# Two projection stages: lanes shuffled instead of second products, roots and reciprocals by token, and feed forward weights prepared elsewhere

## The edit

Both projection stages use another norm: the squares are multiplied as stationary tiles with a single column, so that the variance stands by token on the partitions (128x4), root and reciprocal work on that, and a product of a matrix of ones with diagonals spreads it to all channels. The rotated partner comes from a shuffle of lanes on VectorE. In the second layer lengths, clip and reciprocal are taken by token and head (128x4x20), widened by GpSimd and turned back by a product with the identity; this part runs one batch late. The first layer's projection stage ends with the Hadamard product of W2, the first attention's GpSimd stream holds the butterflies and splits (its loop is unrolled), and the feed forward starts without them.

```diff
+    def pe_mean(self, pe, b):
+        wait(pe, self.s_centred if self.deep > 1 else self.s_scaled, b)
+        for c in range(DT):
+            mm = pe.matmul(self.ps_mean[:, :], self.k.mean_of[:, :], self.k.x[:, c, batch(b)],
+                           start=(c == 0), stop=(c == DT - 1))
+        mm.then_inc(self.s_mean, 1)
+    def dve_centre(self, dve, b):
+        dve.wait_ge(self.s_mean, b + 1)
+        wait(dve, self.s_squared, b - self.deep + 1)
+        wait(dve, self.s_h, b - self.deep + 1)
+        mean2 = self.ps_mean[:, :].rearrange("p (o n) -> p o n", o=1).broadcast_to([P, DT, S])
+        dve.tensor_tensor(self.xc[b % self.deep][:, :, :], self.k.x[:, :, batch(b)], mean2,
+                          ALU.subtract).then_inc(self.s_centred, 1)
...
+    def pe_var(self, pe, b):
+        pe.wait_ge(self.s_squared, b + 1)
+        wait(pe, self.s_std, b)
+        for q in range(QT):
+            for c in range(DT):
+                mm = pe.matmul(self.ps_var[:, q:q + 1], self.sq[b % self.deep][:, c, q * P:(q + 1) * P], self.k.mean_of[:, 0:1],
+                               start=(c == 0), stop=(c == DT - 1))
+        mm.then_inc(self.s_var, 1)
+    def act_std(self, act, b):
+        act.wait_ge(self.s_var, b + 1)
+        wait(act, self.s_rstd, b)
+        act.activation(self.std[:, :], self.ps_var[:, :], ACT.Sqrt,
+                       bias=self.k.eps[:, 0:1]).then_inc(self.s_std, 1)
+    def dve_diag(self, dve, b):
+        dve.wait_ge(self.s_std, b + 1)
+        dve.reciprocal(self.rstd[:, :], self.std[:, :]).then_inc(self.s_rstd, 1)
+        dve.wait_ge(self.s_rstd, b + 1)
+        wait(dve, self.s_wide, b)
+        eye = self.k.ident[:, :].rearrange("p (o n) -> p o n", o=1).broadcast_to([P, QT, P])
+        rstd = self.rstd[:, :].rearrange("p (q o) -> p q o", o=1).broadcast_to([P, QT, P])
+        dve.tensor_tensor(self.diag[:, :, :], eye, rstd, ALU.mult).then_inc(self.s_diag, 1)
+    def pe_wide(self, pe, b):
+        pe.wait_ge(self.s_diag, b + 1)
+        if self.deep > 1:
+            wait(pe, self.s_scaled, b)
+        else:
+            pe.wait_ge(self.s_centred, b + 1)
+        pe.matmul(self.ps_wide[:, :], self.ones[:, :], self.diag[:, :, :].rearrange("p q n -> p (q n)"),
+                  start=True, stop=True).then_inc(self.s_wide, 1)
+    def dve_scale(self, dve, b):
+        dve.wait_ge(self.s_wide, b + 1)
+        rstd2 = self.ps_wide[:, :].rearrange("p (o n) -> p o n", o=1).broadcast_to([P, DT, S])
+        xc = self.xc[b % self.deep]
+        dve.tensor_tensor(xc[:, :, :], xc[:, :, :], rstd2, ALU.mult).then_inc(self.s_scaled, 1)
+        dve.wait_ge(self.s_scaled, b + 1)
+        for c in range(DT):
+            last = dve.tensor_scalar(self.out(b, c), xc[:, c, :],
+                                     self.k.mod_of(self.l, self.scale, c, b),
+                                     self.k.mod_of(self.l, self.shift, c, b), ALU.mult, ALU.add)
+        last.then_inc(self.s_h, 1)
...
+        HALF_TURN = [i // L.HD * L.HD + (i + L.HD // 2) % L.HD for i in range(32)]
+        rot = [[sb(pre + f"rot{t}_{w}", [P, S]) for t in range(ROT)] for w in range(2)]
...
-                    for dst, w, m in ((ps_x[t % 2], wq if t < DT else wkv, M), (ps_r[t % 2], wqr if t < DT else wkr, MR)):
-                        for c in range(DT):
-                            lhs = w[:, c, t * P:(t + 1) * P] if t < DT else w[:, c, :]
-                            mm = pe.matmul(dst[0:m, :], lhs, h[:, c, batch(b)],
-                                           start=(c == 0), stop=(c == DT - 1))
+                    for c in range(DT):
+                        lhs = wq[:, c, t * P:(t + 1) * P] if t < DT else wkv[:, c, :]
+                        mm = pe.matmul(ps_x[t][:, :], lhs, h[b % 2][:, c, :], start=(c == 0), stop=(c == DT - 1))
...
-                    pe.matmul(ps_n[:, :], head_sum[t // DT][0:r, :], sq[t][0:r, :],
-                              start=True, stop=True).then_inc(s_sum, 1)
...
+                    for q in range(QT):
+                        mm = pe.matmul(ps_s[:, q, :], sq[t][0:r, q * P:(q + 1) * P], by_head[t][0:r, :],
+                                       start=(t == 0 and q == 0), stop=(t == ROT - 1 and q == QT - 1))
+                    mm.then_inc(s_sum, 1)
+                def spread(b, t):
+                    r = rows[t]
+                    pe.wait_ge(s_uscale, ROT * b + t + 1)
+                    wait(pe, s_unit, ROT * b + t)
+                    for q in range(QT):
+                        mm = pe.matmul(ps_n[0:r, q * P:(q + 1) * P], scale[t][:, q, :], k.ident[:, :], start=True, stop=True)
+                    mm.then_inc(s_spread, 1)
...
+                    for n in range(FT // 2):
+                        wait(pe, s_w2h, n)
+                        pe.matmul(ps_f[:, :], k.hadamard[:, :], k.w2[0][:, 2 * n:2 * n + 2, :].rearrange("p f d -> p (f d)"),
+                                  start=True, stop=True).then_inc(s_had, 1)
...
-                    dve.tensor_tensor(rot[t][0:r, :], ps_x[t % 2][0:r, :], cos[t // DT][0:r, :], ALU.mult)
-                    dve.tensor_tensor(rot_sin[t][0:r, :], ps_r[t % 2][0:r, :], sin[t // DT][0:r, :],
-                                      ALU.mult).then_inc(s_free, 1)
-                    dve.wait_ge(s_free, n + 3)
-                    dve.tensor_tensor(rot[t][0:r, :], rot[t][0:r, :], rot_sin[t][0:r, :],
-                                      ALU.add).then_inc(s_rot, 1)
+                    wait(dve, s_rest, n + 1 - 2 * ROT)
+                    dve.stream_shuffle(swapped[t][0:r, :], ps_x[t][0:r, :], HALF_TURN).then_inc(s_swap, 1)
+                    dve.tensor_tensor(x[0:r, :], ps_x[t][0:r, :], cos[t // DT][0:r, :], ALU.mult).then_inc(s_free, 1)
+                    dve.wait_ge(s_swap, n + 1)
+                    dve.tensor_tensor(swapped[t][0:r, :], swapped[t][0:r, :], sin[t // DT][0:r, :], ALU.mult).then_inc(s_sin, 1)
+                    dve.wait_ge(s_free, n + 1)
+                    dve.wait_ge(s_sin, n + 1)
+                    dve.tensor_tensor(x[0:r, :], x[0:r, :], swapped[t][0:r, :], ALU.add).then_inc(s_rot, 1)
+                def invert(b):
+                    dve.wait_ge(s_len, b + 1)
+                    dve.tensor_scalar(clipped[:, :, :], length[:, :, :], 1e-12, None, ALU.max).then_inc(s_clip, 1)
+                    dve.wait_ge(s_clip, b + 1)
+                    wait(dve, s_uscale, ROT * b)
+                    dve.reciprocal(inverse[:, :, :], clipped[:, :, :]).then_inc(s_inv, 1)
                 def to_unit(b, t):
-                    n, r = ROT * b + t, rows[t]
-                    dve.wait_ge(s_len, n + 2)
-                    dve.tensor_scalar(length[t][0:r, :], length[t][0:r, :], 1e-12, None,
-                                      ALU.max).then_inc(s_clip, 1)
-                    dve.wait_ge(s_clip, n + 1)
-                    dve.reciprocal(rot_sin[t][0:r, :], length[t][0:r, :]).then_inc(s_inv, 1)
-                    dve.wait_ge(s_inv, n + 1)
-                    if t < DT:
-                        last = dve.scalar_tensor_tensor(out=rot[t][0:r, :], in0=rot[t][0:r, :],
-                                                        scalar=temp[0:r, t:t + 1], in1=rot_sin[t][0:r, :],
-                                                        op0=ALU.mult, op1=ALU.mult)
-                    else:
-                        last = dve.tensor_tensor(rot[t][0:r, :], rot[t][0:r, :], rot_sin[t][0:r, :], ALU.mult)
-                    last.then_inc(s_unit, 1)
...
+                    n, r, x = ROT * b + t, rows[t], rot[b % 2][t]
+                    dve.wait_ge(s_spread, n + 1)
+                    dve.tensor_tensor(x[0:r, :], x[0:r, :], ps_n[0:r, :], ALU.mult).then_inc(s_unit, 1)
                 norm.dve_centre(dve, 0)
-                norm.dve_finish(dve, 0)
...
+                def root(b):
+                    act.wait_ge(s_sum, ROT * b + ROT)
+                    wait(act, s_clip, b)
+                    act.activation(length[:, :, :], ps_s[:, :, :], ACT.Sqrt).then_inc(s_len, 1)
...
+                def widen(b, t):
+                    n, first = rows[t] // L.HD, (0, P // L.HD, L.H)[t]
+                    pool.wait_ge(s_inv, b + 1)
+                    wait(pool, s_spread, ROT * (b - 1) + t + 1)
+                    by_row = [x[:, :, first:first + n].rearrange("p q (n o) -> p q n o", o=1).broadcast_to([P, QT, n, L.HD])
+                              for x in (inverse, temp)]
+                    pool.tensor_tensor(scale[t][:, :, :].rearrange("p q (n d) -> p q n d", d=L.HD), by_row[0], by_row[1],
+                                       ALU.mult).then_inc(s_uscale, 1)
...
+                def fly(n, t):
+                    step, op = (1, 2, 4)[n], (ALU.add, ALU.subtract)[t]
+                    src, dst = (w.rearrange("p (a t s) d -> p a t (s d)", t=2, s=step)
+                                for w in (k.w2[(n + 1) % 2][:, :, :], k.w2[n % 2][:, :, :]))
+                    wait(pool, s_fly, 2 * n)
```

(219 more changed lines are left out.)

226 lines of the change are left out of this document (103 added, 123 removed).

## What the kernel has to compute

```python
h = _layernorm(x, axis=-1) * (1 + ca) + sa
x = x + ga * _L0_attn_ref(h, Wq, Wk, Wv, Wo)      # 32 heads of 8, 8 key heads, full softmax
h = _layernorm(x, axis=-1) * (1 + cb) + sb
x = x + gb * _L0_ffn_ref(h, W1, W2, W3)           # (fwht(silu(h W1) * (h W3))) W2
h = _layernorm(x, axis=-1) * (1 + ca) + sa
x = x + ga * _L1_attn_ref(h, Wq, Wkv, Wo, qk_temp)  # 16 heads of 16, 4 key heads, window of 32
h = _layernorm(x, axis=-1) * (1 + cb) + sb
x = x + gb * _L1_ffn_ref(h, ...)                  # top 2 of 8 experts, and a shared one
...
def _rotate_half(x):
    return jnp.concatenate([-x[..., d:], x[..., :d]], axis=-1)
def _apply_rope(x, cos, sin):
    return x * cos + _rotate_half(x) * sin
...
# second layer alone, after the rotation:
q = q / jnp.linalg.norm(q, axis=-1, keepdims=True).clip(1e-12) * qk_temp[None]
k = k / jnp.linalg.norm(k, axis=-1, keepdims=True).clip(1e-12)
```

## Where the time went without the edit

| what | value |
|---|---|
| median of 3 runs | 2853.96 us |
| profiled execution | 2852.51 us, span 2850.5 us |
| VectorE / PE / ScalarE / GpSimd busy | 63% / 82% / 44% / 29% of the span |
| from 35 to 185 us, most of the first layer's projections: PE / VectorE / GpSimd busy | 124.82 / 106.76 / 53.29 us of 150 |
| first layer's attention, GpSimd busy from 185 to 980 us | 89.93 us of 795 |
| GpSimd subtraction of a whole feed forward weight, 128x2048 | 9.95 us for two, 4.49 us for the third |
| second layer's projections, first centring to last centring | 1292.00 to 1490.41 us |

### Profiler output for the unedited kernel

One profiled execution on the slowest core, in us unless ns is written; L12 is line 12 of the kernel. 1 busy time (PEld: TensorE's weight loads), 2 busy tenths in 40 slices (PEclk: granted clock), 3 DMA queues, 4 the chain that ended last, 5 costly groups with the idle time before them and its releaser, 6 DMA issues. The chain is left out here.

```text
span 2850.5 us, 42906 instructions
## 1 busy us (share of the span) xinstructions
PE 2345.6 (82%) x15423; PEld 1432.7 (50%) x15456; DVE 1783.0 (63%) x2538; ACT 1245.3 (44%) x1766; POOL 820.0 (29%) x1190
## 2 busy tenths in 40 slices
PE   6858888888887599997664899775997999999961
PEld 4321222222224377772221676433775999999961
DVE  3749999999994533336886565452433566666634
ACT  1326888888882243432332334023443334333410
POOL 0431111111110222221222111002640666665656
PEclk9988999999999799998886999877998999999985
DMA  3551222222213100001222443331112122222114
GB/s 143 164 158 47 69 69 70 69 69 69 68 63 93 45 1 0 0 0 55 66 84 89 114 137 114 124 114 33 52 67 71 39 77 79 100 76 76 42 56 147
DMA packets 165402, 214.37 MB, mean 75 GB/s; under 512 B 24384, under 2 KB 124000, under 8 KB 162144
## 3 DMA queue, kind: packets, MB, share of 16 engines
q1 hardware_dynamic: 159072, 195.06, 21.1%
q0 software_dynamic: 6144, 16.79, 1.9%
HBM read 110.98 MB, written 99.61 MB: 74 GB/s over the span
## 5 line engine op out<-in xcount | busy, mean ns | idle before, releaser
L806 DVE TENSOR_REDUCE att_top<-att_ps_m 128x1 f32<-128x512 f32 x1024 | 635.2, 683 | 43.2 <-PE att_ps_m L716 42.0
L792 ACT ACTIVATE att_prob<-att_ps_s 128x1024 f32<-128x1024 f32 x512 | 502.7, 1023 | 94.3 <-PE att_ps_s L734 94.3
L716 PE MATMUL att_ps_m<-att_kx,att_qx 56*128 56x512 bf16 x1024 | 331.4, 393 | 99.0 <-DVE att_top L806 73.6
L734 PE MATMUL att_ps_s<-att_qx,att_kx 59*128 59x512 bf16 x1024 | 319.5, 387 | 2.1 <-ACT att_prob L792 1.8
L2014 POOL TENSOR_TENSOR exp_hid_low<-exp_hid,exp_hid_high 128x256 fp32r<-128x256 f32 x320 | 245.9, 792 | 209.2 <-DVE exp_hid_high L2047 209.2
L716 PEld LDWEIGHTS att_ps_m<-att_kx,att_qx 56*128 56x128 bf16 x1024 | 81.6, 94 | 432.4 <-DVE att_top L806 349.3
L746 PE MATMUL att_ps_o<-att_prob,att_v 128*32 128x512 f32 x2048 | 273.7, 606 | 0.8 <-ACT att_prob L792 0.5
L2047 DVE CAST exp_hid_high<-exp_hid 128x256 fp32r<-128x256 f32 x320 | 129.6, 417 | 138.8 <-ACT exp_hid L1977 137.4
L124 PE MATMUL exp_ps_h<-exp_x_low,exp_w_high 128*128 128x256 f32 x640 | 194.8, 304 | 2.8 <-POOL exp_w_low L2003 2.8
L1977 ACT ACTIVATE exp_hid<-exp_ps_h,exp_b 128x256 f32<-128x256 f32 x320 | 151.7, 474 | 88.8 <-PE exp_ps_h L126 81.2
L125 PE MATMUL exp_ps_h<-exp_x_high,exp_w_low 128*128 128x256 f32 x640 | 182.2, 285 | 0.0
(11 more groups left out here) (281 smaller groups left out, 5316.8 us busy)
## 6 DMA issues: line engine op xcount, KB each, us to landing
o_rows<-att_o SPq DMA_DIRECT2D x96, 256.0 KB, 2.2
exp_w<-in_exp_w SPq DMA_DIRECT2D x16, 1024.0 KB
att_qx<-q_parts SPq DMA_DIRECT2D x128, 112.0 KB
q_parts<-prj_parts SPq DMA_DIRECT2D x16, 768.0 KB, 3.4
att_qx<-q_parts SPq DMA_DIRECT2D x32, 384.0 KB
expert_rows<-row_zero SPq DMA_DIRECT2D x42, 256.0 KB, 3.0
exp_rows<-expert_rows SPq DMA_DIRECT2D x42, 256.0 KB
expert_out<-exp_y SPq DMA_DIRECT2D x40, 256.0 KB
```

Of the source, the lines that this page charges most:

```text
L716: pe.matmul(bank(step)[:, :], qx[u][lo:lo + DOT, jj, q * P:(q + 1) * P], kx[u][lo:lo + DOT, :], start=True, stop=True).then_inc(s_unit, 1)
L734: mm = pe.matmul(ps_s[half][:, j % HALF, :], kx[u][lo:lo + FULL, kt * P:(kt + 1) * P], qx[u][lo:lo + FULL, j // TILES, :], start=True, sto ...
L792: act.activation(prob[:, kt % 2, HALF * half:HALF * (half + 1), :], ps_s[half][:, :, :], ACT.Exp, scale=SCALE).then_inc(s_prob, 1)
L806: dve.tensor_reduce(top[n % 2][:, col:col + 1], bank(("top", UNITS * n + m))[:, :], AX.X, ALU.max).then_inc(s_top, 1)
```

## Forecast, written ahead of the run

VectorE was taken to set the pace in both projection stages; 2854 - 18 (first layer) - 82 (second layer) - 24 (feed forward) + 2 (attention) = 2732 us, with a range of 2700 to 2766 us.

## Measured

Faster: a run takes 3.7% less time than it did.

The changed kernel took 2752.2 us (median of 4 executions, 2740.12 to 2752.64) where the kernel before took 2854.03 us: a ratio of 0.9633, with a 95% interval from 0.9605 to 0.9661, so 102 us less. Run again later beside other kernels it took 2752.12 us against 2850.46 us, ratio 0.9649 [0.9628, 0.9671]. The forecast was 2732 us, 122 us less.

The account below looks back on a forecast made before the run.

Parts of the forecast that it names:

- Feed forward start: Start of the feed forward: without the butterflies, about 6 us stay between ready deviation and first product, 24 us less.
- First layer: First layer's projections: a batch falls from 16.9 to about 14.5 us, 18 us less over 7 to 8 batches.
- Second layer: Second layer's projections: a batch falls from 30.8 to 19 us; 90 us saved, less 8 us for a longer tail.
- Attention: First attention: weight preparation in pieces of up to 5 us fits GpSimd's 8.85 us pauses; 2 us charged.
- The Hadamard tail: End of the first layer's projections: four Hadamard products with their copies hide mostly behind the last stores; no size given.

## Review

### Why the prediction was right in direction and range, and 20 us too fast

The forecast was 2732 us, a sum of four terms: first layer's projections 18 us less, second layer's 82 less, feed forward 24 less, attention 2 more. A typical execution took 2752 us. The first two terms were 16 us too large each; the feed forward gave 6 us more than forecast, the attention cost 2 us less, and stretches that the change does not touch were 2 us shorter. That the total missed by 20 us and not by 32 is in part luck.

- **Main cause.** The kernel before spent four reciprocals of 128x512, 3.35 us each, on VectorE in every batch of the second layer. With small ones in their place (0.12 and 0.65 us) that stage fell from 277.2 to 211.2 us. With three per batch put back, the stage took 287.2 us and the kernel 2823.58 us instead of 2752.12 us; the rest of the change in this stage brings nothing without the small reciprocals of the head lengths. This part was forecast as 82 us and gave 66.
- **Feed forward start: right way, under-sized.** I forecast 24 us from moving the weights' butterflies and splits away; the stage gave 30 us. The part that I priced, from the ready deviation to the first product, fell by 21.7 us: it took 30.0 us and now takes 8.3, where I kept 6. Another 7.0 us I had not looked for: the deviation itself comes 5.1 us after the first centring instead of 12.1 us, since ScalarE had waited for the weights until 942.55 us and cast one of them before it took the squares.
- **First layer: this step failed.** I forecast 14.5 us a batch and 18 us less in all; batches took 17.0 us in the mean of a typical execution where they had taken 16.7, and the stretch up to the attention gave 1.9 us (6.7 us in the fastest profile), which came from ahead of and behind the batches. The step said that VectorE's sum of work and shorter waits for TensorE set the time of a batch. The shuffle was priced rightly (0.72 us, against 0.69 forecast). What was missing is what TensorE does with the time it no longer works: it idled 2.84 us in front of the variance, its granted clock fell from 1.00 to 0.50, and the second query product took 3.74 us instead of 1.88, with VectorE waiting 2.41 us for it. With three useless products put into the gap the clock stayed at 0.96, the batches took 15.0 us in the mean, the stretch up to the attention was 17.5 us shorter than before the change, where 18 us were forecast, and the kernel took 2734.7 us, 17.4 us less than without them.
- **Second layer: mechanism right, size off.** 19 us a batch were forecast and 20.8 were the rule, with single ones of 23. Filling products alone brought the stage from 211.2 to 207.3 us, three quarters of the small products left out alone left it at 211.9 us, and both together brought it to 198.8 us and the batches to 19.8 us. So 12.4 of the missing 16 us come back when the small products are fewer and the clock is held at 0.91, and neither alone brings back more than 3.9 us. The term left out both: the time of the small products on TensorE and the clock behind its gaps. How much of it is each was not separated further, and the last 4 us stay open.
- **Attention: right.** GpSimd's pieces of 1.9 to 4.6 us fit into pauses of 8.85 us; the stretch took 728.5 us instead of 728.9, where I had charged 2 us.
- **The Hadamard tail**, four products with W2 at the end of the first layer's projections, takes rounds of 2.86 us behind the last batch, at a granted clock of 0.50. It does not show in the sum because the kernel before had a tail of its own: there ScalarE waited 7.32 us for the store of the values of the last batch but one. From the first rotation of the last batch to the attention it took 35.4 us before and takes 31.5 us now. The change issues that store earlier. This is read from the timelines and was not isolated by a run.
- **What I did not foresee** is that two executions of the same changed kernel differ by 11 us, with stages that run on the same instructions in different times, such as the gate's (85.3 and 91.7 us). There the median product took 0.69 and 1.06 us, by the clock that was granted.

### What to carry to other kernels

A full-width reciprocal (128x512) costs 3.35 us where 128x4 values cost 0.12 to 0.18 us and 128x80 values 0.65 us. If the same value would stand on all partitions, or on all rows of a head, take the reciprocal by token and spread it again by a product; in the second layer, where the reciprocals lay in the loop that each batch must pass, this was the main gain. When work is taken from TensorE, look for the gap that it leaves: the granted clock behind the gap decides whether the gain arrives, and a few products that nothing reads, put into the gap, can bring it back: three per batch gave 17.4 us in the first layer. Where TensorE has no room for them they gain nothing that could be told from noise, as in the second layer. A stage whose time doesn't move although its slowest engine got lighter should be read by windows of 2 us with the granted clock, before any theory on stores or ports.

### What the runs showed of the hardware

- In the first layer's projections a wait of 2.84 us of TensorE was followed by about 6 us at a granted clock of 0.50, in which it was busy without a pause. A wait of 0.59 us (with the fillers), of 0.92 us (in an early batch) or of 1.14 us (before the change) in the same place was not.
- A TensorE that is busy by the profile does not always have the full clock. In the second layer it was busy for 78.91 of 84 us, with many products of 20, 1 and 128 columns, at a granted clock of 0.80. With three products of 512 columns added to each batch it was 0.92. Before the change, busy for 60.47 us, it was 0.89.
- Less work can take as long: with some 13 us less of TensorE work in 84 us (66.16 instead of 78.91 us busy) the granted clock was 0.74 instead of 0.80, and the stage took 211.9 against 211.2 us.
- VectorE's addition of two 128x512 tiles from its own memory took 0.69 us alone and 1.46 us where GpSimd worked at the same time (the sum of the rotation, at 102.6 us in the changed kernel's profile), while multiplications that read one input from PSUM, TensorE's accumulator memory, took 0.66 to 0.67 us beside GpSimd. In the slow addition GpSimd had begun 0.25 us earlier; where VectorE began first (at 111.0 us), its addition kept 0.69 us and GpSimd's took 1.45 us instead of 1.15.
